# Output weight by blocks of 128 rows, float32 feed-forward and stores by halves in an 8-core decoder layer

## The edit

- The second half of w_out (blocks 2 and 3 of x2) is laid out in another order: a chunk holds four units for one block of 128 rows, instead of two units for two blocks. Block 2 is complete after the sixth w_out chunk, block 3 after the eighth. A side of value products is then two groups of four 128-column matmuls in place of one group of four with 256 columns.
- The last chunk still comes in three parts (1,024, 512 and 512 columns), each now one contiguous block of memory.
- The feed-forward multiplies float32 operands directly: one matmul per block. The splits and their copies on ScalarE and VectorE go.
- Rows, statistics, residual and feed-forward of block 2 move ahead of the seventh w_out chunk; feed-forward of blocks 0 and 1 moves to either side of the fifth chunk's value products.
- EPS goes into the partial statistics early, so that the aggregate feeds GpSimd's power directly.
- The result is computed and stored in two halves of 256 columns.

```diff
 FFN_LOADS_BEFORE = 6
+LAST_PARTS = (slice(0, 1024), slice(1024, 1536), slice(1536, 2048))
 Plan = namedtuple("Plan", "keys heads per_chunk units")
...
                     sp.dma_start(weights[:, n % RING, :], stream[n]).then_inc(weights_in[n % RING], 16)
                 else:
+                    flat = stream[n].rearrange("p w -> (p w)")
                     for i in range(3):
-                        part = last_parts[i]
-                        sp.dma_start(weights[:, n % RING, part], stream[n][:, part]).then_inc(last_in[i], 16)
+                        at = LAST_PARTS[i]
+                        part = flat[at.start * P:at.stop * P].rearrange("(p w) -> p w", p=P)
+                        sp.dma_start(weights[:, n % RING, at], part).then_inc(last_in[i], 16)
                 if n == 1:
                     sp.dma_start(bias_tail_sb, bias_tail).then_inc(bias_in, 16)
-            sp.wait_ge(result_done, 1)
-            sp.dma_start(out, result[:]).then_inc(out_stored, 16)
-            sp.wait_ge(out_stored, 16)
+            for i in range(2):
+                sp.wait_ge(result_done, i + 1)
+                sp.dma_start(out[:, half_of(i)], result[:, half_of(i)]).then_inc(out_stored, 16)
+            sp.wait_ge(out_stored, 32)
         @block.gpsimd
...
                 pool.wait_ge(var2_done, 1)
-                inv_sqrt(rstd_2, var_x2).then_inc(rstd2_done, 1)
+                inv_sqrt(rstd_2, mv_x2[:, 1:2]).then_inc(rstd2_done, 1)
             few_keys = is_fast(pool)
...
                         value_products(n)
                 turned_x2(0)
-                hi_of_x2(0)
                 if plan is fast:
-                    for n in range(PARTS, 2 * PARTS):
+                    for n in range(PARTS, PARTS + 2):
+                        value_products(n)
+                turned_x2(1)
+                if plan is fast:
+                    for n in range(PARTS + 2, 2 * PARTS):
                         value_products(n)
                     act.wait_ge(vo_done[0], 2 * PARTS + 1)
                     act.copy(vo_rows[:, 1, P:2 * P], vo_ps[0][:, 0:P]).then_inc(vo_copied[0], 1)
-                turned_x2(1)
                 turned_x2(2)
-                act.wait_ge(x2_hi_done, 2)
-                hi_of_x2(2)
             few_keys = is_fast(act)
...
             def value_products(n):
                 dve.wait_ge(vo_done[1], n + 1)
                 dve.tensor_copy(vo_rows[:, 1, :], vo_ps[1][:, 0:2 * P]).then_inc(vo_copied[1], 1)
...
             def stats_of(k):
                 dve.wait_ge(x2_rows_done, k + 1)
                 for i, c in enumerate(range(stages[k].start, stages[k].stop)):
                     dve.bn_stats(stats_x2[:, 6 * c:6 * c + 6], place_of_rows(k)[:, cols(i)]).then_inc(x2_stats_done, 1)
+            def add_eps_to_stats():
+                dve.wait_ge(x2_stats_done, 2)
+                squares = stats_x2[:, 2:3]
+                dve.tensor_scalar(squares, squares, EPS * D, None, ALU.add).then_inc(eps_added, 1)
             def residual_of(k):
...
                     for n in range(PARTS + 1):
                         value_products(n)
-                lo_of_x2(0)
                 stats_of(0)
                 if plan is fast:
                     value_products(PARTS + 1)
                 residual_of(0)
+                add_eps_to_stats()
                 if plan is fast:
                     value_products(PARTS + 2)
+                stats_of(1)
+                residual_of(1)
+                if plan is fast:
                     dve.wait_ge(vo_done[1], 2 * PARTS)
                     dve.tensor_copy(vo_rows[:, 1, 0:P], vo_ps[1][:, 0:P]).then_inc(vo_copied[1], 1)
-                hi_of_x2(1)
-                lo_of_x2(1)
-                stats_of(1)
                 stats_of(2)
                 dve.wait_ge(x2_stats_done, DC)
-                dve.bn_aggr(mv_x2, stats_x2.rearrange("p (n s) -> p n s", s=6)).then_inc(x2_stats_done, 1)
-                dve.wait_ge(x2_stats_done, DC + 1)
-                dve.tensor_scalar(var_x2, mv_x2[:, 1:2], EPS, None, ALU.add).then_inc(var2_done, 1)
-                lo_of_x2(2)
-                residual_of(1)
+                dve.wait_ge(eps_added, 1)
+                dve.bn_aggr(mv_x2, stats_x2.rearrange("p (n s) -> p n s", s=6)).then_inc(var2_done, 1)
                 residual_of(2)
                 dve.wait_ge(residual_done, len(stages))
                 dve.wait_ge(f_done, 1)
                 dve.wait_ge(rstd2_done, 1)
-                dve.scalar_tensor_tensor(result[:], f_ps[:], rstd_2, residual[:], ALU.mult, ALU.add).then_inc(result_done, 1)
+                for i in range(2):
+                    dve.scalar_tensor_tensor(result[:, half_of(i)], f_ps[:, half_of(i)], rstd_2, residual[:, half_of(i)],
+                                             ALU.mult, ALU.add).then_inc(result_done, 1)
             few_keys = is_fast(dve)
...
             def output_weight(n):
-                return chunk("o", n).rearrange("p (i c j t) -> p i c j t", i=2, c=2, j=4)
-            def last_output_weight(i):
-                pe.wait_ge(last_in[i], 16)
-                return weights[:, place("o", 2 * PARTS - 1) % RING, :].rearrange("p (i c j t) -> p i c j t", i=2, c=2, j=4)
+                if n < PARTS:
+                    return chunk("o", n).rearrange("p (i c j t) -> p i c j t", i=2, c=2, j=4)
+                if n < 2 * PARTS - 1:
+                    return chunk("o", n).rearrange("p (i j t) -> p i j t", i=4, j=4)
+                return weights[:, place("o", n) % RING, :].rearrange("p (i j t) -> p i j t", i=4, j=4)
+            def unit_of(n, side, i):
+                return 4 * (n % 2) + 2 * side + i
+            def products_of_unit(n, side, i, to):
+                w = output_weight(n)
+                for j in range(fast.heads):
+                    mm = pe.matmul(to[group_rows(j), :], v_turned[:, unit_of(n, side, i), group_rows(j)],
+                                   w[:, 2 * side + i, j, :], start=True, stop=True)
+                return mm
             def value_products(n, side):
-                u = 2 * (n % PARTS) + side
                 if n == 0:
...
                 if n == PARTS - 1:
                     pe.wait_ge(v_turn_copied, fast.units)
-                w = output_weight(n) if n < 2 * PARTS - 1 else last_output_weight(0)
-                for j in range(fast.heads):
-                    mm = pe.matmul(vo_ps[side][group_rows(j), 0:2 * P], v_turned[:, u, group_rows(j)], w[:, side, :, j, :],
-                                   start=True, stop=True)
+                if n < PARTS:
+                    w = output_weight(n)
+                    for j in range(fast.heads):
+                        mm = pe.matmul(vo_ps[side][group_rows(j), 0:2 * P], v_turned[:, 2 * n + side, group_rows(j)],
+                                       w[:, side, :, j, :], start=True, stop=True)
+                else:
+                    products_of_unit(n, side, 0, vo_ps[side][:, cols(0)])
+                    mm = products_of_unit(n, side, 1, vo_ps[side][:, cols(1)])
                 mm.then_inc(vo_done[side], 1)
             def last_value_products(i):
-                side = 1 - i
-                pe.wait_ge(vo_copied[side], 2 * PARTS - 1 + i)
-                w = last_output_weight(1 + i)
-                for j in range(fast.heads):
-                    mm = pe.matmul(vo_ps[side][group_rows(j), 0:P], v_turned[:, fast.units - 1, group_rows(j)], w[:, 1, i, j, :],
-                                   start=True, stop=True)
-                mm.then_inc(vo_done[side], 1)
+                n = 2 * PARTS - 1
+                pe.wait_ge(last_in[i], 16)
+                if i == 0:
+                    value_products(n, 0)
+                elif i == 1:
+                    pe.wait_ge(vo_copied[1], n)
+                    products_of_unit(n, 1, 0, vo_ps[1][:, cols(0)]).then_inc(vo_done[1], 1)
+                else:
+                    pe.wait_ge(vo_copied[0], n + 1)
+                    products_of_unit(n, 1, 1, vo_ps[0][:, cols(0)]).then_inc(vo_done[0], 1)
             def add_product(n, side, i, last=False):
-                c = 2 * (n // PARTS) + i
-                return pe.matmul(x2_turn_ps[c], vo_rows[:, side, cols(i)], prob_turned[:, 2 * (n % PARTS) + side, :],
-                                 start=False, stop=last)
+                c, u = (i, 2 * n + side) if n < PARTS else (n // 2, unit_of(n, side, i))
+                return pe.matmul(x2_turn_ps[c], vo_rows[:, side, cols(i)], prob_turned[:, u, :], start=False, stop=last)
             def add_products(n, side):
                 pe.wait_ge(vo_copied[side], n + 1)
-                last = n == PARTS - 1 and side == 1
+                last = side == 1 and n in (PARTS - 1, PARTS + 1)
                 add_product(n, side, 0)
...
             def last_piece():
                 n = 2 * PARTS - 1
-                value_products(n, 0)
                 last_value_products(0)
-                pe.wait_ge(vo_copied[0], n + 1)
```

(79 more changed lines are left out.)

27 lines of the change are left out of this document (removed).

## What the kernel has to compute

```python
def reference(...):
    attn = einsum('ds,td->st', w1, w2) * sparse_mask
    x = x + gelu(layernorm(x) @ attn + b2)
    # 32 heads of 128, keys and values from ctx_4096 (128 rows)
    h = rmsnorm(layernorm(x), ln_weight)
    q, k, v = h @ w_q.T, ctx @ w_k.T, ctx @ w_v.T
    score = softmax(where(mask, q @ k.T + position_bias, -inf))
    x = x + layernorm(x) + (score @ v).reshape(128, 32 * 128) @ w_out.T   # w_out: 512 x 4096
    # feed-forward: one 512 x 512 matmul with a rank-16 LoRA chosen by the batch index
    y = layernorm(x)
    x = x + y @ weight.T + bias + (lora(y) if lora_on else 0)
    return x
```

## Where the time went without the edit

| | us |
|---|---|
| median of 3 runs (lowest, highest) | 132.92 (132.86, 133.81) |
| profiled execution, its own time | 132.72 |
| its span on the slowest core (core 2) | 130.9 |
| spans of the eight cores | 129.6 to 130.9 |
| busy: PE, PEld, DVE, ACT, POOL | 95.1, 55.8, 43.4, 29.4, 7.3 |
| DMA: 39.26 MB, mean rate over the span | 300 GB/s |

### One profiled run, no edit

The page is one execution under the profiler, slowest core; times in us unless marked ns, Lnnn a source line. Parts: engine busy times, 40 slices in busy tenths (PEclk is TensorE's granted clock), DMA queues, the critical chain, the costliest instruction groups (busy, mean ns, idle before and its releaser), DMA issues.

```text
span 130.9 us, 2382 instructions; the slowest of 8 cores (129.6 to 130.9 us)
## 1 busy us (share of the span) xinstructions
PE 95.1 (73%) x984; PEld 55.8 (43%) x984; DVE 43.4 (33%) x120; ACT 29.4 (22%) x85; POOL 7.3 (6%) x24
## 2 busy tenths in 40 slices
PE   0039999997848678738769729766858957789980
PEld 0023454443426362623544613544445644555650
DVE  0400000711513352272646442685626001132261
ACT  3020010003462321321221311274132301301120
POOL 3210000700420000000000000000000000000010
PEclk9999999999999999999999995999999999999998
DMA  3999999999999999999999999999999999999102
GB/s 81 240 303 303 338 350 320 340 338 355 323 315 345 345 335 333 328 328 355 340 355 313 335 335 348 328 338 348 330 318 270 310 318 343 368 313 268 48 3 88
DMA packets 5982, 39.26 MB, mean 300 GB/s; under 512 B 673, under 2 KB 673, under 8 KB 1490
## 3 DMA queue, kind: packets, MB, share of 16 engines
q1 hardware_dynamic: 5968, 39.09, 90.9%
q10 hardware_dynamic: 2, 0.00, 0.0%
HBM read 38.83 MB, written 0.26 MB: 299 GB/s over the span
## 4 chain that ended last, share of the span: by engine, by line
DMA 55%; PE 33%; ACT 4%; DVE 3%; issue 1%; SPq 0%; DVEq 0%
DMA weights<-stream 50%; PE bank L726 13%; DMA w_sb<-w 6%; PE bank L764 3%; PE bank L1014 3%; PE bank L719 3%; PE bank L806 2%; PE bank L839 2%; PE bank L1082 2%; PE bank L795 2%; PE bank L997 1%; PE bank L790 1%; DVE g_rows L572 1%; ACT g_turned L354 1%; ACT q_turned L345 1%
## 5 line engine op out<-in xcount | busy, mean ns | idle before, releaser
L726 PE MATMUL bank<-w_sb 128*128 128x512 f32 x32 | 16.8, 686 | 8.6 <-DMA w_sb<-w 8.6
L806 PE MATMUL bank<-weights,own_sb 128*32 128x128 f32 x512 | 16.6, 275 | 1.9 <-DMA weights<-stream 1.2
L806 PEld LDWEIGHTS bank<-weights,own_sb 128*32 128x32 f32 x512 | 13.3, 109 | 5.1 <-issue 2.8
L839 PE MATMUL bank<-weights,k_turned 128*32 128x512 f32 x64 | 9.1, 639 | 7.9 <-DMA weights<-stream 7.9
L726 PEld LDWEIGHTS bank<-w_sb 128*128 128x128 f32 x32 | 6.9, 222 | 17.0 <-DMA w_sb<-w 8.6
L795 PE MATMUL bank<-g_turned,q_turned 128*128 128x128 f32 x64 | 9.1, 285 | 5.8 <-ACT g_turned L354 4.6
L795 PEld LDWEIGHTS bank<-g_turned,q_turned 128*128 128x128 f32 x64 | 7.7, 191 | 7.5 <-issue 6.1
L997 PE MATMUL bank<-weights,store 128*32 128x256 f32 x120 | 8.1, 384 | 3.5 <-DMA weights<-stream 3.5
L1014 PE MATMUL bank<-store 128*128 128x128 f32 x64 | 9.5, 290 | 0.5 <-ACT store L374 0.2
L1014 PEld LDWEIGHTS bank<-store 128*128 128x128 f32 x64 | 8.0, 190 | 3.4 <-ACT store L374 3.2
L572 DVE COPY g_rows<-bank 128x512 f32<-128x512 f32 x8 | 5.5, 689 | 10.1 <-PE bank L839 10.1
(11 more groups left out here) (108 smaller groups left out, 101.9 us busy)
## 6 DMA issues: line engine op xcount, KB each, us to landing
weights<-stream SPq DMA_DIRECT2D x31, 1024.0 KB, 31.7
w_sb<-w SPq DMA_DIRECT2D x2, 1024.0 KB, 9.0
ffn_w<-sparse_mask SPq DMA_DIRECT2D x1, 1024.0 KB, 13.3
ffn_w<-ffn_weight SPq DMA_DIRECT2D x1, 1024.0 KB, 8.1
store<-bias_tail SPq DMA_DIRECT2D x1, 512.0 KB, 19.0
weights<-stream SPq DMA_DIRECT2D x1, 512.0 KB, 33.1
weights<-stream SPq DMA_DIRECT2D x2, 256.0 KB, 29.7
own_sb<-own SPq DMA_DIRECT2D x1, 352.0 KB, 3.7
```

The costliest lines, as they stand in the source:

```text
L726: mm = pe.matmul(mix_ps[c][:], w12_sb[:, d, 0, cols(c)], w12_sb[:, d, 1, :], start=d == 0, stop=d == DC - 1)
L806: mm = pe.matmul(dst[group_rows(j), 0:P], ctx_tail_sb[:, c, :], w[:, c, j, :], start=c == 0, stop=c == DC - 1)
L839: mm = pe.matmul(g_ps[group_rows(j), :], k_turned[:, u % 2, 0, group_rows(j)], w[:, j, :, :], start=True, stop=True)
```

## A guess before measuring

DMA's weight stream was taken to bound the body until 116.82 us, then TensorE alone to the end. Terms 0.45 + 0.85 - 0.25 - 0.5 - 0.1 gave +0.45 us: 133.3 us forecast, range 131.9 to 134.4.

## Measured

The kernel now needs 1.3% more time.

The change made the kernel slower: ratio of the times 1.0134, 95% interval 1.0107 to 1.0161 (34 runs of each, beside each other: 134.96 us median after, 133.79 before, so 1.17 us between the medians).

A forecast was written before the change was run, and what follows sets the result against it.

The forecast's parts named there:

- the term for the last piece of w_out: Output stage, last piece of w_out: it gets tighter by about 0.25 us.
- the forecast's sum: Start of output stage to end: 0.45 + 0.85 - 0.25 - 0.5 - 0.1 = +0.45 us.
- Until 116.8 us the weight stream bounds the kernel, then TensorE alone; the sixth chunk's value products come 0.45 us late.: Body, then output stage: weights bound until 116.82 us; TensorE's added work reaches 117.4 where the next chunk began at 116.95.
- The core that ended last before stands for the one that ends last after.: Output stage: unstated assumption that the one core looked at stands for the latest core; no size given.
- Block 2's copy, rows and feed-forward between two chunks cost 0.85 us more.: Behind the sixth chunk: copy wait 0.35, turning 0.3 and a 0.92 us multiply where 0.70 stood; 0.85 us more.
- A float32 matmul costs 0.92 us against 0.70 for three fp32r ones.: Feed-forward of each block: one float32 512-column matmul about 0.92 us against 0.70, four forwards growing 0.9 us in all.
- Narrow value products keep their price.: Second half of w_out: 128-column products at 0.032 us each against 0.068 for 256 columns, so no added cost.
- The forecast's way to slower: Narrow value products at short-run price: 0.11 us more per side, longer copy waits, 134.5 us; slower by over 1% 0.23.
- 0.5 us less from the last copy to the result.: Kernel's end: statistics, aggregate and GpSimd's power end last; about 1.7 us where it was 2.2, 0.5 less.
- Result in halves 0.1 more, half stores 0.2 less.: Result and store: halves cost 0.1 us more than 0.75, the later half store gives 0.2 back; -0.1 in the sum.

## Review

### Why the prediction was wrong

The main cause of the slowdown is TensorE's new order. Rows and feed-forward of x2's first blocks were put ahead of the fifth chunk's value products, and those of block 2 ahead of the seventh's, each behind a ScalarE copy that TensorE now waits for. TensorE's own work and hand-overs from the first x2 copy (ScalarE's copy of blocks 0 and 1) to the result grew from 13.5 to 16.0 us in every core, and the waits for weights in that stretch (median 1.37 us per core) could pay for only about half of it. With the order and the fp32r form put back, and weight layout, last piece, early EPS and half stores kept, the ratio to the kernel before was 1.0029 (0.999 to 1.0067), where the whole change gave 1.0134, and that stretch less waits was back at 13.5 to 13.9 us.

The forecast was 133.3 us, 0.4 above the 132.92 us then on record for the kernel before, within 1%, range 131.9 to 134.4. The median was 134.96 us, outside the range. The miss of 1.7 us has two halves. In 34 runs beside the changed kernel the kernel before took 133.79 us and not the 132.92 us of three runs: 0.9 us, which is no step of the forecast, and without which 1.2 us of slowdown would have lain within its range. The other 0.8 us is the slowdown itself, 1.17 us where 0.4 was forecast.

**The step that failed** is the term for the last piece of w_out: it was put at 0.25 us less and was 0.24 us more. From its first value products to the end of the last x2 copy it took 3.15 us (122.16 to 125.31) and takes 3.39 us (124.14 to 127.53). The traces show where it lies. Before, one addition (two records) stood between a copy of the value products and the last value products (123.29 to 123.71); now two stand there (125.28 to 125.92), 0.22 us more, and the rest up to the end of the x2 copy takes as long as before although one copy is left in place of two. Put in what was measured in the slowest cores of the two profiles, and the forecast's sum goes from 0.45 to 1.0 us (0.30 to the sixth chunk, 0.86 for block 2, 0.24 for the last piece, less 0.34 and 0.08 at the end); half a microsecond of the difference is this one term. Point by point:

- *Until 116.8 us the weight stream bounds the kernel, then TensorE alone; the sixth chunk's value products come 0.45 us late.* Right in kind, for the core that was looked at: from the copy's end to those value products it was 4.00 us and is 4.30 (113.76 to 118.06), so 0.30 late, against 4.45 forecast. The sum let that core's two waits for weights, 0.78 and 0.60 us, absorb what was added. It was luck that this core is typical (the median wait is 1.37 us); other cores had as little as 0.20. What reading one core left out can be estimated from the kernel before: if each core's result starts 2.45 us later less its own waits, the latest start moves from 127.49 us (core 2) to 128.67 us (core 1), 1.2 us, where core 2 alone gives 1.1.
- *The core that ended last before stands for the one that ends last after.* This was taken for granted. In the changed kernel it was core 2, whose first x2 copy began at 113.39 us, 0.8 us later than in the slowest core before (112.58); over all eight cores the medians differ by 0.2 us only. Its granted clock was 0.59 from 90 to 100 us. That the dip made the copy late is not shown: before, core 1 with 0.62 in that stretch began at 112.75 us, and core 2 with 1.00 there at 112.58. What the traces do show is what a late start costs. Before, core 1 still ended at 129.8 us, 1.1 earlier than the slowest, which waited for weights; after, nothing is left to absorb it.

The two rows (stretch, its length, busy us and count of PE, PEld, DVE, ACT and POOL, granted clock, DMA share, GB/s); first core 1 before:

```profile
90.00:100.00 10.00, 8.18 (x61) 5.15 (x59) 4.62 (x11) 2.64 (x9) 0.00 (x0) 0.62 1.01 337
```

and core 2 after:

```profile
90.00:100.00 10.00, 8.67 (x65) 5.44 (x61) 3.07 (x8) 2.08 (x7) 0.00 (x0) 0.59 1.00 332
```

Both are a mix of the two levels, 1.2 and 2.4 GHz, with TensorE busy 8.2 and 8.7 of 10 us; dips of this kind are in both kernels.

- *Block 2's copy, rows and feed-forward between two chunks cost 0.85 us more.* Right in the sum, by luck in its parts: from one chunk's value products to the next it was 2.95 us and is 3.81 us. The wait for the copy added 0.60 us, where 0.35 was forecast, the rows 0.16 for 0.3, and float32 0.08 for 0.22.
- *A float32 matmul costs 0.92 us against 0.70 for three fp32r ones.* The direction was right and the size too large: the step to the next instruction is 0.95 us with float32 and 0.87 with three fp32r matmuls in the same place, and the kernel before has 0.87 as well wherever value products follow. Float32 alone, in the old order, added 0.3 to 0.5 us to the 13.5 us and nothing to the spans (median core 132.61 against 132.74 us). The Trainium skill, page "FP8 and Floating Point Precision", section "TensorE Precision Notes", says that true float32 takes four passes through the array. As an estimate from that page, against three fp32r matmuls this would be four to three; the 0.95 against 0.87 us here is less than that, and the measurement decides.
- *Narrow value products keep their price.* Right: 1.08 us for both sides, where it was 1.07. The forecast's way to slower, which hung on them, did not happen.
- *0.5 us less from the last copy to the result.* Right in kind, 0.34 us: 2.18 before, 1.84 after, with GpSimd's power the last wait as forecast. Rows and one feed-forward (0.87 us before) left this place for an earlier one, and the end became only 0.34 us shorter.
- *Result in halves 0.1 more, half stores 0.2 less.* From the start of the result to the span's end it was 3.41 us and is 3.33 us. That the halves are the reason is not shown: with one operation and one store in the changed kernel it was a median of 3.26 us, and 3.44 in the changed kernel beside it. On small transfers the Trainium skill, page "Perfetto Trace Analysis", section "DMA Optimizations", says that DMAs under 2 KB carry a significant overhead each. Rows of 1 KB instead of 2 KB show no such cost in these profiles: each half landed in 2.0 to 2.1 us, the whole in 2.1 to 2.4 us.

So of the 2.45 us that the chain grew (medians, 13.53 to 15.98), about 0.4 is float32 and about 1.8 is the order. With three fp32r matmuls the changed order has 15.5 to 15.6 us where nothing stalls, and the old order, with all else of the change kept, a median of 13.7: the order. The same 15.5 to 15.6 against 16.0, and the kernel before with float32 alone against 13.5, give float32. The 0.2 us that are left are layout, last piece and tail together. Going from the first copy to the result, up to the sixth chunk it is 1.74 us (in core 1 before against core 2 after), block 2's part 0.86, the last piece 0.24 and the end minus 0.34, float32's part included. The two waits for x2's copies, 0.6 us each, are only part of that: the other part is work that had stood beside the statistics at the end, or had filled a wait for weights or for other copies, and stands in front of the value products now.

What stays open: how much of the 1.3% in time is order alone with float32 kept. The run that put the order back so far that the x2 copies are hidden, and kept float32, had a chain of 14.6 to 14.8 us apart from stalls, 1.2 to 1.4 less than the changed kernel, but took 1.0091 (1.0039 to 1.0143) of the kernel before, on a chip where weights come later and the changed kernel was not run, and TensorE stalled in seven of its eight cores for 0.1 to 1.7 us in a place where the changed kernel does not. With fp32r as well, the same order took 1.0118 (1.0034 to 1.0201) there, which this account does not fully explain. And weight layout, last piece, EPS and half stores are cleared as the main cause, but not of up to 0.7% (the upper end of the interval of the run that kept them).

### What to carry to other kernels

Where a weight stream and an engine take turns as the limit, take the slack from every core and not from the one that ended last: sum the engine's own work in the stage with its waits taken out, add what the change puts on it, take off each core's own waits, and see which core is then the latest. Measure the kernel before as often as the change will be measured: three runs were 0.9 us below 34. In-order work that needs a copy from another engine belongs behind an independent group of matmuls, as before this change, where the copy cost nothing; moving it ahead added two waits of 0.6 us to the chain although each group of value products kept its price. And count what stands between the last wait and the last matmuls: one more addition there turned a forecast gain into a loss of 0.2 us.

### What the runs showed of the hardware

- Time outside the spans differs between builds. Time less longest span was 1.8 us for the kernel before, the changed one and five experiments, but 3.3 us with float32 alone in the kernel before, 3.4 to 3.7 us with one store in the changed kernel, and 1.8 to 3.6 us from run to run with half of its feed-forward left out. The first instructions in those profiles stand where they do in the others. What takes the extra time was not found; it alone makes "float32 costs 1%" out of spans that are equal, and "one store costs the same as two" out of spans that are not.
- A chain of TensorE work repeats to 0.1 us over cores and over two sets of runs (15.97 to 16.08 us less waits in all 24 cores of three profiles: the changed kernel twice and the one with one store), while the eight spans of one run differ by 1 to 5 us. On one chip it did not: three builds stalled there in most cores, within a group of matmuls and in all cores of a build at the same place, for up to 1.7 us, and no profile from another chip shows such a stall in this stretch. The kernel before with float32 alone did not stall on that chip either. What stalls TensorE is open.
- The kernel before took a median of 133.3 and 133.4 us on two chips and 136.1 us on a third. Of the four kernels profiled on the third, three waited for weights in every core; the one in the new order with three fp32r matmuls did so in two cores, 0.25 us at most.
- A store can land late. In the seven profiles with half stores, 8 of 56 cores took 5.0 to 6.3 us from the start of the result to the span's end, where the others took 3.2 to 3.7, and none of the 16 cores of the changed kernel's own two profiles was among them; with one store it was 1 of 32, with 4.7 us. What delays them was not found.
